# A token's record holds the residual row and the two numbers of its norm; ScalarE norms the rows of each slot

## The edit

A record becomes 514 float32: the residual row, the scale and the bias. `norm2` still norms the rows of each batch for the router, now into a buffer of its own, `xn`. GpSimd writes scale and bias straight into the record, and the store of the record waits for them and no longer for `norm2`. Each slot's rows are normed again behind their gather, by a new instruction of ScalarE (`norm_slot`), into one of two buffers `f_xn`, from which TensorE transposes. In ScalarE's program the norms of slots 0 and 1 stand ahead of all slots; that of slot s + 2 stands behind `evacuate(s)`, but that of slot 7 behind `evacuate(6)`.

```diff
--- before.py
+++ after.py
@@ -54,7 +54,8 @@
           (3, full_tiles(14), NSLOT - full_tiles(14)))
 FIRST_LATE = PHASES[2][1]
 NONE = 2 * NT
-REC = 2 * DM
+REC = DM + 2
+SCALE, BIAS = DM, DM + 1
 NREC = 4
 MAGIC = 1.5 * 2.0 ** 23
 RING_FIRST, RING_BATCH = 33, 34
@@ -198,7 +199,8 @@
         rs1 = sb("rs1", [128, 3])
         st2 = sb("st2", [128, 6])
         mv2 = sb("mv2", [128, 2])
-        rs2 = sb("rs2", [128, 3])
+        rs2 = sb("rs2", [128, 1])
+        xn = sb("xn", [128, DM])
         logits = sb("logits", [128, NB, NE])
         top = sb("top", [128, NB])
         equal = sb("equal", [128, NB, NE])
@@ -218,6 +220,7 @@
         recs_in = [recs[:, r] for r in range(NREC)]
         y_outs = sb("y_outs", [128, 2, DM])
         y_out = [y_outs[:, 0], y_outs[:, 1], xp_in, k_in]
+        f_xn = sb("f_xn", [128, 2, DM])
         f_xt = sb("f_xt", [128, 2, NC, 128])
         counts_n = sb("counts_n", [128, NE])
         tiles = sb("tiles", [128, NE])
@@ -281,6 +284,7 @@
         slots_ready, expert_ready = sem("slots_ready"), sem("expert_ready")
         tokens_in, cols_ready = sem("tokens_in"), sem("cols_ready")
         rec_in = [sem(f"rec_in{r}") for r in range(NREC)]
+        f_xn_ready = sem("f_xn_ready")
         f_xt_full, f_xt_ready = sem("f_xt_full"), sem("f_xt_ready")
         y_full, y_ready = sem("y_full"), sem("y_ready")
         y_stored = [sem(f"y_stored{r}") for r in range(NREC)]
@@ -363,7 +367,7 @@
                                  w_t[bass.ds(B.b * 2 + piece, 1)].rearrange("o p n -> (o p) n")).then_inc(w_loaded, 16)
 
             def store_record(B):
-                sp.wait_ge(xn2_ready, B.b + 1)
+                sp.wait_ge(ln2_rstd, B.b + 1)
                 stand_alone(sp)
                 sp.dma_start(recs_dram[bass.ds(B.b * ROWS, ROWS)], rec[:, B.p]).then_inc(rec_out[B.p], 16)
 
@@ -445,25 +449,25 @@
                 step().then_inc(pool_const, 1)
                 pool.wait_ge(pool_const, n + 1)
 
-            def rstd(B, stats, mv, rs, done, scale):
+            def rstd(B, stats, mv, spare, scale_to, bias_to, done, factor):
 
                 pool.wait_ge(stats, B.b + 1)
                 stand_alone(pool)
-                chain.add(nc.gpsimd.tensor_scalar(rs[:, 0:1], mv[:, 1:2], EPS, scale, ALU.add, ALU.mult))
-                chain.settle()
-                chain.add(nc.gpsimd.tensor_tensor(rs[:, 1:2], rs[:, 0:1], power[:], ALU.pow))
-                chain.settle()
-                chain.add(nc.gpsimd.tensor_tensor(rs[:, 0:1], rs[:, 1:2], mv[:, 0:1], ALU.mult))
-                chain.settle()
-                nc.gpsimd.tensor_tensor(rs[:, 2:3], rs[:, 0:1], minus[:], ALU.mult).then_inc(done, 1)
+                chain.add(nc.gpsimd.tensor_scalar(spare, mv[:, 1:2], EPS, factor, ALU.add, ALU.mult))
+                chain.settle()
+                chain.add(nc.gpsimd.tensor_tensor(scale_to, spare, power[:], ALU.pow))
+                chain.settle()
+                chain.add(nc.gpsimd.tensor_tensor(spare, scale_to, mv[:, 0:1], ALU.mult))
+                chain.settle()
+                nc.gpsimd.tensor_tensor(bias_to, spare, minus[:], ALU.mult).then_inc(done, 1)
 
             def rstd1(B):
                 wait(pool, qn_ready, B.b)
-                rstd(B, ln1_stats, mv1, rs1, ln1_rstd, float(DH))
+                rstd(B, ln1_stats, mv1, rs1[:, 0:1], rs1[:, 1:2], rs1[:, 2:3], ln1_rstd, float(DH))
 
             def rstd2(B):
                 wait(pool, xn2_ready, B.b)
-                rstd(B, ln2_stats, mv2, rs2, ln2_rstd, 1.0)
+                rstd(B, ln2_stats, mv2, rs2[:], rec[:, B.p, SCALE:SCALE + 1], rec[:, B.p, BIAS:BIAS + 1], ln2_rstd, 1.0)
 
             def copy_values(B):
                 pool.wait_ge(v_loaded, B.b * 16 + 16)
@@ -500,7 +504,7 @@
                     stand_alone(pool)
                 chain.add(nc.gpsimd.tensor_tensor(num[:], num[:], den[:], ALU.mult))
                 chain.settle()
-                nc.gpsimd.tensor_tensor(rec[:, B.p, DM:2 * DM], num[:], x_in[:], ALU.add).then_inc(x1_done, 1)
+                nc.gpsimd.tensor_tensor(rec[:, B.p, 0:DM], num[:], x_in[:], ALU.add).then_inc(x1_done, 1)
 
             def split_maxima(B, g):
 
@@ -697,8 +701,8 @@
 
             def norm2(B):
                 act.wait_ge(ln2_rstd, B.b + 1)
-                nc.scalar.activation(rec[:, B.p, 0:DM], rec[:, B.p, DM:2 * DM], ACT.Identity, bias=rs2[:, 2:3],
-                                     scale=rs2[:, 1:2]).then_inc(xn2_ready, 1)
+                nc.scalar.activation(xn[:], rec[:, B.p, 0:DM], ACT.Identity, bias=rec[:, B.p, BIAS:BIAS + 1],
+                                     scale=rec[:, B.p, SCALE:SCALE + 1]).then_inc(xn2_ready, 1)
 
             def take_rows(B):
                 act.wait_ge(rows_full, B.b + 1)
@@ -731,6 +735,12 @@
                 first, end = GROUPS[group]
                 act.wait_ge(top_ready, group + 1)
                 nc.scalar.activation(gate_exp[:, first:end], below_top[:, first:end], ACT.Exp).then_inc(gate_summed, 1)
+
+            def norm_slot(s):
+                mine = recs_in[s % NREC]
+                act.wait_ge(rec_in[s % NREC], 16 * (s // NREC + 1))
+                nc.scalar.activation(f_xn[:, s % 2], mine[:, 0:DM], ACT.Identity, bias=mine[:, BIAS:BIAS + 1],
+                                     scale=mine[:, SCALE:SCALE + 1]).then_inc(f_xn_ready, 1)
 
             def evacuate(s, bank):
                 act.wait_ge(f_xt_full, s + 1)
@@ -780,6 +790,8 @@
             rounds(act, emit)
 
 
+            norm_slot(0)
+            norm_slot(1)
             for s in range(NSLOT):
                 if s == 1:
                     read_high(Batch(7, 1))
@@ -789,6 +801,9 @@
                 if s == 4:
                     exp_gates(3)
                 evacuate(s, ps_xt[:, s % 2])
+                for later in (s + 1, s + 2):
+                    if 2 <= later < NSLOT and (later == s + 1) == (later == FIRST_LATE):
+                        norm_slot(later)
 
 
         @block.vector
@@ -862,7 +877,7 @@
 
             def stats2(B):
                 dve.wait_ge(x1_done, B.b + 1)
-                chain.add(nc.vector.bn_stats(st2[:], rec[:, B.p, DM:2 * DM]))
+                chain.add(nc.vector.bn_stats(st2[:], rec[:, B.p, 0:DM]))
 
             def mean2(B):
                 chain.settle()
@@ -1002,7 +1017,7 @@
                 dve.wait_ge(y_full, s + 1)
                 wait(dve, y_stored[r], s // NREC * 16)
                 nc.vector.scalar_tensor_tensor(y_out[r], bank, gate_cols[:, phase, col:col + 1],
-                                               recs_in[r][:, DM:2 * DM], ALU.mult, ALU.add).then_inc(y_ready, 1)
+                                               recs_in[r][:, 0:DM], ALU.mult, ALU.add).then_inc(y_ready, 1)
 
             stats1(Batch(0, 0))
             mean1(Batch(0, 0))
@@ -1038,7 +1053,7 @@
                 dve.wait_ge(rec_out[B.p], B.i * 16)
                 chain.add(nc.vector.tensor_tensor(num[:], num[:], den[:], ALU.mult))
                 chain.settle()
-                nc.vector.tensor_tensor(rec[:, B.p, DM:2 * DM], num[:], x_in[:], ALU.add).then_inc(x1_done, 1)
+                nc.vector.tensor_tensor(rec[:, B.p, 0:DM], num[:], x_in[:], ALU.add).then_inc(x1_done, 1)
                 stats2(B)
                 mean2(B)
 
@@ -1194,7 +1209,7 @@
                 pe.wait_ge(xn2_ready, B.b + 1)
                 pe.wait_ge(low_turned, B.b + (1 if B.known(NB - 1) else 2))
                 for c in range(NC):
-                    last = nc.tensor.transpose(rows_bank[:, c * 128:(c + 1) * 128], rec[:, B.p, c * 128:(c + 1) * 128],
+                    last = nc.tensor.transpose(rows_bank[:, c * 128:(c + 1) * 128], xn[:, c * 128:(c + 1) * 128],
                                                identity[:])
                 last.then_inc(rows_full, 1)
 
@@ -1223,9 +1238,9 @@
 
             def turn_slot(s, bank):
 
-                pe.wait_ge(rec_in[s % NREC], 16 * (s // NREC + 1))
+                pe.wait_ge(f_xn_ready, s + 1)
                 for c in range(NC):
-                    last = nc.tensor.transpose(bank[:, c * 128:(c + 1) * 128], recs_in[s % NREC][:, c * 128:(c + 1) * 128],
+                    last = nc.tensor.transpose(bank[:, c * 128:(c + 1) * 128], f_xn[:, s % 2, c * 128:(c + 1) * 128],
                                                identity[:])
                 last.then_inc(f_xt_full, 1)
```

## The program it belongs to

```python
x = x + jnp.tanh(g_xattn[0]) * _L0_xattn_ref(_layernorm(x, axis=-1), ctx_2048, ctx_2048)
x = x + jnp.tanh(g_ffn[0]) * _L0_ffn_ref(_layernorm(x, axis=-1), L0_ffn_wg, L0_ffn_W, L0_ffn_b)

def _layernorm(x, axis=-1, eps=1e-05):
    m = jnp.mean(x, axis=axis, keepdims=True)
    v = jnp.var(x, axis=axis, keepdims=True)
    return (x - m) / jnp.sqrt(v + eps)

def _L0_ffn_ref(x, wg, W, b):
    ...
    logits = xt @ wg
    probs = jax.nn.softmax(logits, axis=-1)
    idx = jnp.argmax(probs, axis=-1)
    gate = jnp.take_along_axis(probs, idx[:, None], axis=1)
    onehot = jax.nn.one_hot(idx, Ev, dtype=x.dtype)
    expert_out = jnp.einsum('nh,eoh->neo', xt, W) + b[None, :, :]
    combine = onehot * gate
    out = jnp.einsum('ne,neo->no', combine, expert_out)
```

## Where the time went without the edit

| what | value |
|---|---|
| time, median of 3 runs | 604.5 us |
| the profiled execution's own time | 604.12 us |
| its span | 602.5 us |
| mean granted TensorE clock | 0.994 |
| PE (matmul) busy | 525.7 us, 87% |
| DVE busy | 446.7 us, 74% |
| ACT busy | 349.4 us, 58% |
| POOL busy | 369.3 us, 61% |
| DMA | 86.73 MB, mean 144 GB/s |
| PE in the slots from 528 us on | 4.08 us a slot: 3.43 of expert matmuls, 0.44 of transposes, 0.21 of bias |

### Its profile

One profiled execution on the slowest core, in us unless ns is written; L12 is line 12 of the kernel. 1 busy time (PEld: TensorE's weight loads), 2 busy tenths in 40 slices (PEclk: granted clock), 3 DMA queues, 4 the chain that ended last, 5 costly groups with the idle time before them and its releaser, 6 DMA issues.

```text
span 602.5 us, 9597 instructions
## 1 busy us (share of the span) xinstructions
PE 525.7 (87%) x2603; PEld 178.8 (30%) x2603; DVE 446.7 (74%) x882; ACT 349.4 (58%) x429; POOL 369.3 (61%) x633
## 2 busy tenths in 40 slices
PE   0066999999999999999989999999998979999994
PEld 0011222323232323323222323323232225444551
DVE  5576789888988989898999899898989565211110
ACT  3210768687777777787867777786766862111110
POOL 6414457786757667676848687876645365645441
PEclk9999999999999999999999999999999999999997
DMA  3946065878575766766555474645241054543410
GB/s 115 218 125 199 17 168 144 206 222 213 163 222 160 193 176 178 196 174 187 113 158 145 124 176 119 171 118 167 78 109 56 6 194 142 178 130 114 126 55 0
DMA packets 36085, 86.73 MB, mean 144 GB/s; under 512 B 10082, under 2 KB 11362, under 8 KB 36016
## 3 DMA queue, kind: packets, MB, share of 16 engines
q1 hardware_dynamic: 23744, 60.38, 38.2%
q0 software_dynamic: 12304, 25.91, 13.2%
HBM read 63.24 MB, written 28.18 MB: 152 GB/s over the span
## 4 chain that ended last, share of the span: by engine, by line
PE 42%; DVE 31%; issue 9%; DMA 6%; POOL 4%; ACT 4%; SPq 1%; POOLq 0%; ACTq 0%; DVEq 0%
DVE neg_max L823 24%; PE ps_pv L1188 11%; PE ps_ring L1151 11%; PE ps_scores L1247 9%; PE ps_scores L1169 6%; ACT probs L745 3%; DMA prep<-k_perm 3%; DMA recs<-recs_dram,token_cols 2%; DVE den_turned L849 1%; POOL prep L480 1%; PE ps_scores L1228 1%; PE ps_pv L1205 1%; PE ps_pv L1197 1%; DVE st L865 1%; PE ps_ring L1157 1%
## 5 line engine op out<-in xcount | busy, mean ns | idle before, releaser
L823 DVE TENSOR_REDUCE neg_max<-ps_ring 128x1 f32<-128x512 f32 x512 | 333.2, 682 | 53.9 <-PE ps_ring L1151 49.0
L745 ACT ACTIVATE probs<-ps_scores 128x1024 f32<-128x1024 f32 x256 | 250.0, 1021 | 85.4 <-PE ps_scores L1169 83.0
L1151 PE MATMUL ps_ring<-stacks 96*128 96x512 bf16 x512 | 199.0, 402 | 51.8 <-DMA stacks<-parts_dram 30.4
L1169 PE MATMUL ps_scores<-stacks 128*128 128x512 bf16 x512 | 153.9, 383 | 7.4 <-issue 3.8
L1188 PE MATMUL ps_pv<-probs,v_ones 128*32 128x512 f32 x1024 | 136.5, 605 | 0.4 <-DVE logits L875 0.4
L1151 PEld LDWEIGHTS ps_ring<-stacks 96*128 96x128 bf16 x512 | 49.4, 97 | 241.8 <-DVE neg_max L823 193.0
L1247 PE MATMUL ps_scores<-w_sb,f_xt 128*128 x184 | 83.2, 593 | 0.0
L1169 PEld LDWEIGHTS ps_scores<-stacks 128*128 128x128 bf16 x512 | 47.9, 101 | 52.4 <-ACT probs L745 16.0
L527 POOL DMA_DIRECT2D stacks<-shift_parts x96 | 49.3, 517 | 20.5 <-POOL shift_parts L520 18.1
L738 ACT COPY f_xt<-ps_scores 128x512 f32<-128x512 f32 x23 | 13.5, 586 | 72.3 <-PE ps_scores L1228 66.0
L1247 PEld LDWEIGHTS ps_scores<-w_sb,f_xt 128*128 128x128 f32 x184 | 34.5, 190 | 33.0 <-issue 32.2
(11 more groups left out here) (139 smaller groups left out, 472.9 us busy)
## 6 DMA issues: line engine op xcount, KB each, us to landing
parts_dram<-prep POOLq DMA_DIRECT2D x16, 768.0 KB
stacks<-parts_dram SPq DMA_DIRECT2D x64, 192.0 KB
stacks<-parts_dram SPq DMA_DIRECT2D x64, 128.0 KB
w_sb<-w_t SPq DMA_DIRECT2D x16, 512.0 KB, 8.5
recs_dram<-rec SPq DMA_DIRECT2D x16, 512.0 KB, 9.4
prep<-x_perm SPq DMA_DIRECT2D x16, 256.0 KB
prep<-k_perm SPq DMA_DIRECT2D x16, 256.0 KB
v_in<-v_t SPq DMA_DIRECT2D x16, 256.0 KB, 9.0
```

The source lines that it names most:

```text
L745: nc.scalar.activation(probs[:, k % 2, 2 * jp:2 * jp + 2], ps_scores[:, jp], ACT.Exp).then_inc(exp_done, 1)
L823: nc.vector.tensor_reduce(neg_max[:, g, j, c:c + 1], ps_ring[:, u.slot(n)], AX.X, ALU.max, negate=True).then_inc(ring_free, 1)
L1151: nc.tensor.matmul(ps_ring[:, u.slot(n + c)], q_stack[0:KS, B.p, g, j, c * 128:(c + 1) * 128], k_stack[0:KS, B.p, g, j], start=True, stop= ...
L1169: last = nc.tensor.matmul(ps_scores[:, jp, j % 2], k_stack[0:KA, B.p, g, j, c * 128:(c + 1) * 128], q_stack[0:KA, B.p, g, j], start=True, ...
```

## Expected

TensorE paces from slot 8 (4.08 us a slot), behind a chain of first gathers, last routing, token table and gathers of slots 7 and 8. Exponential 4.6 late less 1.0 gained: 604.5 + 3.6, about 608.1 us, range 604.8 to 611.0.

## Timing with the edit

The kernel now needs 0.54% more time.

The changed kernel takes 607.44 us (median of 7 runs, 605.86 to 610.26), the kernel before 604.63 us (7 runs, 602.19 to 605.71): a ratio of 1.0054, 95% interval 1.0029 to 1.0078. That is slower by 3.3 us by the ratio (0.0054 x 604.6); the two medians differ by 2.8 us. The profiled execution took 606.65 us, its span is 605.0 us against 602.5, its mean granted clock 0.993.

The account below looks back on a forecast made before the run.

Parts of the forecast that it names:

- the wait that the prediction named: In ScalarE's order, the last batch's exponential of the gates stands behind slot 5's norm, which needs a gather issued at 507.31.
- the late exponential: On ScalarE, the last batch's exponential runs at 510.9 instead of 506.33, 4.6 us late, already net of the first gain.
- The way to the other side: Small gathers land within 2 us and pull all early slots forward, absorbing the exponential's delay: about 603.5 us.
- the first gain: First gathers, ahead of the last batch's routing: landing 1.5 us shorter, a norm of about 0.9 behind: 0.6 us gained.
- The slip from the exponential to slot 7's gather: VectorE waits for the exponential before the ranks, so table, columns and slot 7's gather (520.08) slip as much, 4.6 us.
- The second gain: Gather ahead of slot 8's transpose: landing of 5.25 us shortened by 1.9, a norm of about 0.9 behind: 1.0 us gained.
- The clock: TensorE's second gap could also cost some clock; no size given.
- the attention stage not feel the halved store: The attention stage shows no wait for a record, so halving its store gives nothing there.

## Looking back

### Why the prediction was right, and which of its terms were off

**The main cause.** The change is slower because of one place in ScalarE's order. The exponential of the last batch's gates, 0.2 us of work on the way to the last token table and so to the gathers of slots 7 and later, came to stand behind the new norm of slot 5, and so behind the landing of a gather. It ran at 510.35 us where it had run at 506.33, though its input was there 1.3 us earlier than before. With nothing but that exponential moved ahead of the norms of slots 4 and 5, the kernel took 601.98 us, 0.3% under the kernel before (ratio 0.9968, interval 0.9949 to 0.9987), where the change had been 0.5% over it (1.0054, interval 1.0029 to 1.0078): 5.2 us between the two ratios (0.0086 x 604). In the traces slot 8's transposes came as much earlier, 5.2 us counted from the first gather (44.30 to 39.11). And the kernel before, with only that exponential made to wait for slot 5's gather, took 608.69 us, 4.5 us more (ratio 1.0075). The Trainium skill, "PSUM — Partial Sum Buffer", section "Engine vs sequencer instructions", states that ScalarE's queue is strict FIFO; the exponential that stood ready from 505.0 to 510.35 agrees.

**The forecast as a whole.** The prediction was 608.1 us, 3.6 above the kernel before, in a range of 604.8 to 611.0, with a chance of 0.61 for slower and 0.33 for the same. Measured were 607.44, which is 3.3 above by the ratio and 2.8 by the medians: slower beyond its interval, but by 0.5% only. The sum had two gains, from faster gathers ahead of the last batch's routing and ahead of slot 8, and a loss, the late exponential. All three are in the traces, with the wait that the prediction named. That the sum came so close is in part luck, as several sizes were off and cancelled. In the traces the exponential slipped by 4.0 us, slot 7's gather by 3.2 and slot 8's transpose by 2.8 (528.11 to 530.92), where 4.6, 4.6 and 3.6 were forecast.

**The way to the other side.** The prediction named one: small gathers that land within 2 us, so that the delay is absorbed and the time is about 603.5 us. The gather that held the exponential took 3.59 us, and none of the 23 less than 2.1.

**The loss, the late exponential.** It was forecast at 510.9 us, 4.6 late, and ran at 510.35, 4.0 late. The gather that held it took 3.59 us where 3.3 was assumed, but went out at 506.02, 1.3 us earlier than before where 0.6 was forecast, as the first gain was larger.

**The first gain, mis-sized.** The prediction let the first gathers land 1.5 us sooner and took off 0.9 for a norm behind them, a gain of 0.6 us. The first four landed 2.1 us sooner by their median (5.9 to 3.8). The norms of slots 0 and 1 ran in one piece from 491.35 to 492.87, straight behind ScalarE's last copy of the attention stage, with no wait for a gather. From the first gather to that of slot 5 it was 19.40 us, and 20.49 before, a gain of 1.1; another 0.2 us is that this execution came into the slots earlier. The norms took nothing from this gain: with the exponential moved it is 19.42 us with them and 19.39 without. With the norms left out VectorE waited 0.65 us there for GpSimd's `recip_turned`, work of the last batch's attention, so faster gathers alone would have given no more.

**The slip from the exponential to slot 7's gather, too large.** The prediction let the token table, the columns read from it and slot 7's gather slip by as much as the exponential. The exponential slipped by 4.0 us and slot 7's gather by 3.2 (520.08 to 523.31). Before, TensorE's matmuls for the ranks ended at 507.62, and VectorE's step on them (`place`) began at 507.66, 1.11 us behind the end of the exponential. After, they were long done, and the same step came 0.57 us behind it. With the exponential moved ahead, the trace names these matmuls as what `place` waited for (0.29 us). That slack of 0.5 us took up most of the difference; the read of the table landed 0.2 us faster besides (515.33 to 518.78 before, 518.77 to 522.00 after).

**The second gain, right in size, in part lost.** Slot 8's gather with its norm was to be 1.0 us faster than the bare gather of before. It took 4.25 us (issued at 525.95, normed at 530.20) against 5.25, so 1.0 us. But TensorE made that transpose only at 530.92, with no idle time before it: it was held by its own work, not by the gather.

**The clock, named but not priced.** The prediction said that a gap of TensorE could cost some clock, and left it out of the sum. TensorE waited 4.75 us for slot 6's rows, and a granted clock of 0.50 followed, the lower of the two levels, with 1.3 us of extra TensorE time over one slot (5.81 us against 4.48). The kernel with this gap filled by 20 matmuls whose result nobody reads kept 1.00 and took 607.24 us (ratio 1.0061, interval 1.0042 to 1.008), no better than the change. By its trace only 0.3 us came back; in the rest of the time lost to the clock TensorE would have waited for the norms of slots 7 and 8 anyway.

**What the norm itself costs.** With the exponential moved and the norms of the slots left out altogether, the kernel took 601.94 us, against 601.98 with them. By the traces they cost 0.8 us once, ahead of slot 8 (38.30 us without and 39.11 with them, from the first gather to slot 8's transpose). In the steady slots a norm of 0.81 us costs nothing: TensorE goes at 4.08 us a slot with and without it. The prediction also had the attention stage not feel the halved store, and that held: the norm of the last batch but one began at 485.95 us and at 486.16 before.

### What to carry to other kernels

When work is added to an engine that has time to spare, look at what stands behind each new wait in that engine's program order, not at its busy share: here ScalarE was busy for 60% of the time, and 0.2 us of work behind a new wait for a DMA cost 5.2 us. Put short instructions that a long chain hangs on ahead of instructions that wait for a transfer. And price a stretch at the lower clock only after asking whether the engine would have waited in it anyway.

### What the runs showed of the hardware

- Halving an indirect gather of 128 rows (4,096 to 2,056 bytes a row) took its median landing from 4.3 to 3.4 us, far from half, and the longest from 6.0 to 3.8. The Trainium skill, "DMA: Bandwidth & Descriptors", section "Anatomy of one DMA — SWDGE (gpsimd) path", fits a fixed 2.0 us and a part by bytes, which makes an estimate of 0.6 us less for 255 KB less; the traces have 0.9. The longest landings of before were those of the first four gathers, issued some 1.3 us apart beside a store of a record (512 KB, 257 after the change): 5.9 us by their median, and 3.8 after. Which of the two, the gathers in flight or the store, made them long was not tested.
- TensorE's granted clock fell to 0.50 behind idle stretches of 4.75 us (the changed kernel) and 4.84 us (the kernel before with the held exponential), and stayed at 1.00 when 4.48 us of matmuls stood in that stretch. The slot behind took 5.8 and 7.0 us of TensorE, and 4.5 at 1.00.
